# Shared expert of the last four token chunks of layer one, moved behind the routed experts

## The diff under test

Twelve of layer one's sixteen chunks keep their shared expert in the attention stage: `PLAN` gives steps 1, 4, 7 and 8 two chunks and steps 2, 3, 5 and 6 one chunk each, and step 9 none. A step of one chunk puts its three units in places 0, 2 and 4 of the six. The transposed rows of chunks 8 to 15 are kept in the buffers `yt`. The shared expert of chunks 12 to 15 runs in the new `finish`, in the same block as `experts`: their first two chunks are split into high and low parts ahead of the experts, and the matmuls follow the last expert's, in the PSUM banks of the experts. The final sums are in `finish` too. They take turns with the late units on VectorE; the loads go into 3 buffers of `yt` and 10 in the space of the experts' weights; the stores are issued by SyncE, on the queue of the loads, where ScalarE issued them before.

```diff
+LATE = (0, 4)
+
+PLAN = {1: 2, 2: 1, 3: 1, 4: 2, 5: 1, 6: 1, 7: 2, 8: 2, 9: 2}
+assert sum(PLAN[s] for s in range(1, GROUPS + 1)) == CHUNKS - LATE[1]
...
         layer(nc, k, sb, ps, 0, xa, xs_dram, ys_dram, ys_v, w)
-        layer(nc, k, sb, ps, 1, xa, xs_dram, ys_dram, ys_v)
-        combine(nc, k, sb, xa, ys_v, out_v)
+        layer(nc, k, sb, ps, 1, xa, xs_dram, ys_dram, ys_v, out=out_v)
...
+LATE_XT = CHUNKS - 8
+
+
+def late_xt(k, c):
+
+    flat = k.yt[:].rearrange("p c i d -> p (c i d)")
+    return flat[:, (c - LATE_XT) * 512:(c - LATE_XT + 1) * 512]
...
+def unit_at(s, i):
+
+    each = 3 * PLAN[s]
+    first = 3 * sum(PLAN[t] for t in range(1, s))
+    if each == 6:
+        return first + i
+    return first + i // 2 if i % 2 == 0 else None
...
-            second = experts(nc, k, sb, ps, sem, ctx, n, xs, ys, ys_v, ended)
+            second, over = experts(nc, k, sb, ps, sem, ctx, n, xs, ys, ys_v, ended)
+            third = (finish(nc, k, sb, sem, ctx, xa, ys_v, out, over) if n == 1
+                     else None)
...
-                    second[2](dve)
+                    second[2](dve, third and third[2][0])
+                    if third:
+                        third[2][1](dve)
...
+        def unit(m):
+            if m is None:
+                return
+            gates(m)
+            if m % 3 == 0 and 2 <= m // 3 + 1 < shared:
+                low(m // 3 + 1)
+            if m % 3 == 1:
+                outs(m // 3 - 1)
+
...
-            wait(act, gate, c // 2 - 1)
-            wait(act, lo, c - 3)
-            act.activation(xt[c % 4][:], p_t[:], ACT.Copy).then_inc(xtr, 1)
+            if n == 1 and c >= LATE_XT:
+                act.wait_ge(x2r, CHUNKS - 3 + (c - LATE_XT) // 2)
+            else:
+                wait(act, gate, c // 2 - 1)
+                wait(act, lo, c - 3)
+            act.activation(xt_of(c), p_t[:], ACT.Copy).then_inc(xtr, 1)
...
-                    ups(m)
-                downs(m - 2)
+                m = unit_at(s, i)
+                if m is not None:
+                    if i > 0 or s == 1 or not attending:
+                        ups(m)
+                    downs(m - 2)
...
-        for c in range(4):
-            load_y(sp, ys_v, c, k.yt[:, c], k.y_in[n][c])
+        if n == 0:
+            for c in range(4):
+                load_y(sp, ys_v, c, k.yt[:, c], k.y_in[n][c])
...
+        if early:
+            early(dve)
...
-def combine(nc, k, sb, rs, ys, out):
...
+    over = dict(x=p_x, u=p_u, a=p_a, read=[(aa, PAIRS), (xlo, PAIRS), (turned, PAIRS)])
+    return [sync, gpsimd, vector, scalar, tensor], over
...
+def finish(nc, k, sb, sem, ctx, rs, ys, out, over):
+
+    late = LATE[1]
+    first = CHUNKS - late
+    xth = [sb(f"z_xth{r}", [P, 512], F32R, ctx) for r in range(2)]
+    xtl = [sb(f"z_xtl{r}", [P, 512], F32R, ctx) for r in range(2)]
+    sil = [sb(f"z_sil{r}", [P, 512], ctx=ctx) for r in range(2)]
+    gated = [sb(f"z_gated{r}", [P, 3, 512], ctx=ctx) for r in range(2)]
+    p_hg = [over["u"][r // 2][:, r % 2] for r in range(4)]
+    p_z = [over["x"][:], over["a"][:]]
+    names = ("hi", "lo", "up_h", "up", "silu", "aa", "down", "outr", "half", "ysum",
+             "stored")
+    (hi, lo, up_h, up, silu, aa, down, outr, half, ysum, stored) = (
+        sem(f"z_{m}") for m in names)
+    y_in = [sem(f"z_in{c}") for c in range(CHUNKS)]
+
+    def parts(tile):
+
+        flat = tile[:].bitcast(F32)
+        size = 2 * CHUNK * D
+        return [flat[:, r * size:(r + 1) * size].rearrange("p (i d) -> p i d", d=2 * D)
+                for r in range(E * UP // size)]
+
+    buffers = [k.yt[:, 0], k.yt[:, 1], k.yt[:, 2]] + parts(k.w13l) + parts(k.w13h)
+    many = len(buffers)
+
+    def chunk(c):
+
+        return rs[:, c * CHUNK:(c + 1) * CHUNK]
+
+    def sync(sp):
+        for c in range(many):
+            load_y(sp, ys, c, buffers[c], y_in[c])
+        for c in range(CHUNKS):
+            sp.wait_ge(ysum, c + 1)
+            sp.dma_start(out[:, c // 2, c % 2 * CHUNK:(c % 2 + 1) * CHUNK],
+                         chunk(c)).then_inc(stored, 16)
+            if c + many < CHUNKS:
+                load_y(sp, ys, c + many, buffers[c], y_in[c + many])
+        sp.wait_ge(stored, 16 * CHUNKS)
+
+    def low(dve, c):
+        dve.wait_ge(hi, c + 1)
+        wait(dve, up, 3 * (c - 1))
+        dve.tensor_tensor(xtl[c % 2][:], late_xt(k, first + c), xth[c % 2][:].bitcast(F32),
+                          ALU.subtract).then_inc(lo, 1)
+
+    def vector_early(dve):
+        for c in range(2):
+            low(dve, c)
+        for r in range(2):
+            dve.memset(gated[r][96:97, 2], 1.0)
+
+    def vector(dve):
+        def gates(m):
+            c, f = divmod(m, 3)
+            wd = FEAT[f][1]
+            dve.wait_ge(silu, m + 1)
+            dve.wait_ge(up, m + 1)
+            wait(dve, down, m - 5)
+            dve.scalar_tensor_tensor(
+                gated[c % 2][0:wd, f], p_hg[(2 * m + 1) % 4][0:wd],
+                k.sb13[0:wd, 1, f:f + 1], sil[m % 2][0:wd], ALU.add, ALU.mult
+                ).then_inc(aa, 1)
+
+        def outs(c):
+            dve.wait_ge(down, 3 * (c + 1))
+            part = chunk(first + c)
+            dve.scalar_tensor_tensor(
+                part, p_z[c % 2].rearrange("p (i n) -> p i n", n=D), 0.5, part,
+                ALU.mult, ALU.add).then_inc(outr, 1)
+
+        def sums(c):
+            if c >= first:
+                dve.wait_ge(outr, c - first + 1)
+            dve.wait_ge(y_in[c], 16)
+            y = buffers[c % many]
+            dve.tensor_tensor(chunk(c), chunk(c), y[:, :, 0:D], ALU.add).then_inc(half, 1)
+            dve.wait_ge(half, c + 1)
+            dve.tensor_tensor(chunk(c), chunk(c), y[:, :, D:2 * D], ALU.add
+                              ).then_inc(ysum, 1)
+
+        added = 0
+        for m in range(3 * late):
+            gates(m)
+            if m % 3 == 0 and 2 <= m // 3 + 1 < late:
+                low(dve, m // 3 + 1)
+            if m % 3 == 1 and m > 3:
+                outs(m // 3 - 1)
+            if m > 4:
+                sums(added)
+                added += 1
+        outs(late - 1)
+        for c in range(added, CHUNKS):
+            sums(c)
+
+    def high(act, c):
+        wait(act, up, 3 * (c - 1))
+        act.activation(xth[c % 2][:], late_xt(k, first + c), ACT.Copy).then_inc(hi, 1)
+
+    def scalar_early(act):
+        for c in range(2):
+            high(act, c)
+
+    def scalar(act):
+        for m in range(3 * late):
+            f = m % 3
+            wd = FEAT[f][1]
+            act.wait_ge(up_h, m + 1)
+            wait(act, aa, m - 1)
+            act.activation(sil[m % 2][0:wd], p_hg[2 * m % 4][0:wd], ACT.Silu,
+                           bias=k.sb13[0:wd, 0, f:f + 1]).then_inc(silu, 1)
+            if f == 2 and m // 3 + 2 < late:
+                high(act, m // 3 + 2)
+
+    def tensor(pe):
+        def ups(m):
+            c, f = divmod(m, 3)
+            o, wd = FEAT[f]
+            if f == 0:
+                pe.wait_ge(lo, c + 1)
+            for g in range(2):
+                wait(pe, (silu, aa)[g], m - 1)
+                cols = slice(g * SH + o, g * SH + o + wd)
+                products = ((k.sw13h, xth), (k.sw13h, xtl), (k.sw13l, xth))
+                for q, (w_, x_) in enumerate(products):
+                    last = pe.matmul(p_hg[(2 * m + g) % 4][0:wd], w_[:, cols],
+                                     x_[c % 2][:], start=q == 0, stop=q == 2)
+                last.then_inc((up_h, up)[g], 1)
+
+        def downs(m):
+            c, f = divmod(m, 3)
+            wd = 97 if f == 2 else P
+            pe.wait_ge(aa, m + 1)
+            if f == 0:
+                wait(pe, outr, c - 1)
+            for q in range(CHUNK):
+                tok = slice(q * P, (q + 1) * P)
+                last = pe.matmul(p_z[c % 2][:, tok], gated[c % 2][0:wd, f, tok],
+                                 k.sw2[0:wd, f], start=f == 0 and q == 0, stop=f == 2,
+                                 skip_group_check=True)
+            last.then_inc(down, 1)
+
+        for done, value in over["read"]:
+            pe.wait_ge(done, value)
+        for m in range(3 * late + 2):
+            if m < 3 * late:
+                ups(m)
+            if m > 1:
+                downs(m - 2)
+
+    return [sync, None, (vector_early, vector), (scalar_early, scalar), tensor]
```

More of the change, by code:

```diff
@@ L165, in load_y, with bank_users, layer @@
     sp.dma_start(buffer, ys[:, c // 2, c % 2 * CHUNK:(c % 2 + 1) * CHUNK]).then_inc(done, 16)
-def layer(nc, k, sb, ps, n, xa, xs, ys, ys_v, w=None):
+def unit_at(s, i):
[4 more added lines that the diff above has]
+    return first + i // 2 if i % 2 == 0 else None
+def bank_users(shared):
+    pair, before, before_attention, last = {}, {}, {}, [None, None]
+    for s in range(-1, GROUPS + 1):
+        a = s + 1
+        if a < GROUPS:
+            before_attention[a] = tuple(last)
+            last = [("attention", a)] * 2
+        if s < 1:
+            continue
```

(85 more changed lines are left out.)

36 lines of the change are left out of this document (20 added, 16 removed).

## The program it belongs to

```python
x = x + 0.5 * ffn(layernorm(x))
x = x + attn(layernorm(x))      # linear attention, 16 heads of 8, phi(t) = elu(t) + 1
x = x + 0.5 * ffn(layernorm(x))

def ffn(x):
    scores = softmax(x @ gate_w + gate_b)          # 16 experts
    top_vals, top_idx = top_k(scores, 2)
    a = silu(x_e @ w1[e] + b1[e]) * (x_e @ w3[e] + b3[e])      # 176 wide, routed
    y = sum over the two experts of cw * (a @ w2[e] + b2[e])
    z = silu(x @ sw1 + sb1) * (x @ sw3 + sb3) @ sw2 + sb2      # 352 wide, shared
    return y + z
```

## Where the time went without the edit

| | before |
| --- | --- |
| time, median of 3 runs (lowest to highest) | 939.53 us (937.99 to 940.53) |
| span of the profiled execution | 938.3 us |
| PE busy | 789.3 us (84%) |
| GpSimd (POOL) busy | 562.5 us (60%) |
| VectorE (DVE) busy | 582.3 us (62%) |
| ScalarE (ACT) busy | 469.9 us (50%) |
| attention stage with layer one's front | about 440 to 706 us |
| routed experts of layer one, PE's part | about 706 to 893.7 us |
| loads, final sums and stores | 902.7 to 938.3 us |

### Its profile

One profiled execution on the slowest core, in us unless ns is written; L12 is line 12 of the kernel. 1 busy time (PEld: TensorE's weight loads), 2 busy tenths in 40 slices (PEclk: granted clock), 3 DMA queues, 4 the chain that ended last, 5 costly groups with the idle time before them and its releaser, 6 DMA issues. The chain is left out here.

```text
span 938.3 us, 20437 instructions
## 1 busy us (share of the span) xinstructions
PE 789.3 (84%) x5348; PEld 702.2 (75%) x5349; DVE 582.3 (62%) x2162; ACT 469.9 (50%) x969; POOL 562.5 (60%) x585
## 2 busy tenths in 40 slices
PE   3779999994999999963878999999888999999910
PEld 2567788774999999962657777887768999999900
DVE  7567787562555555545667777866644555555536
ACT  4245556531555555533666676765524555555500
POOL 1355777772677777772146677665753777777730
PEclk9979999997999999995989999999999999999955
DMA  6941222132233333325212121111132333333359
GB/s 230 153 98 55 73 69 68 49 89 71 86 104 100 103 101 102 98 71 183 67 40 84 38 92 35 35 35 35 51 100 78 102 101 102 102 106 94 92 184 378
DMA packets 86121, 90.46 MB, mean 96 GB/s; under 512 B 20647, under 2 KB 69677, under 8 KB 86061
## 3 DMA queue, kind: packets, MB, share of 16 engines
q1 hardware_dynamic: 65918, 48.04, 20.4%
q0 software_dynamic: 17408, 35.95, 11.6%
q10 hardware_dynamic: 2736, 5.77, 1.6%
HBM read 47.45 MB, written 44.37 MB: 98 GB/s over the span
## 5 line engine op out<-in xcount | busy, mean ns | idle before, releaser
L421 POOL DMA_INDIRECT xs<-f_xrow,f_slot x256 | 255.3, 997 | 135.5 <-issue 69.6
L1497 POOL DMA_INDIRECT ys<-e_y,xin x144 | 137.9, 958 | 87.5 <-DVE e_y L1534 45.6
L1497 POOL DMA_INDIRECT ys<-e_y,e_x x144 | 137.9, 958 | 43.9 <-issue 42.4
L1628 PE MATMUL e_py<-w,e_at 97*128 (+1 forms) x1152 | 152.2, 274 | 1.5 <-ACT e_at L1560 1.5
L1628 PEld LDWEIGHTS e_py<-w,e_at 97*128 97x128 f32 (+1 forms) x1152 | 139.9, 191 | 2.3 <-issue 2.2
L1522 DVE TENSOR_TENSOR e_a<-e_pu,e_sil 128x352 f32<-128x352 f32 x144 | 75.6, 525 | 97.3 <-ACT e_sil L1554 96.1
L1251 PEld LDWEIGHTS f_pz<-sw,f_gated 128*128 128x128 f32 (+1 forms) x768 | 103.0, 197 | 15.9 <-DVE f_gated L627 5.4
L1554 ACT ACTIVATE e_sil<-e_pu 128x352 f32<-128x352 f32 x144 | 66.8, 464 | 90.3 <-PE e_pu L1600 90.3
L1251 PE MATMUL f_pz<-sw,f_gated 128*128 128x128 f32 (+1 forms) x768 | 104.7, 281 | 3.4 <-DVE xa L637 3.4
L1598 PE MATMUL e_pu<-w13h,e_xth 128*128 x288 | 106.8, 371 | 0.0
L1021 ACT ACTIVATE f_sil<-f_phg,sb 128x512 f32<-128x512 f32 (+1 forms) x96 | 65.2, 684 | 83.0 <-PE f_phg L1237 76.9
(11 more groups left out here) (175 smaller groups left out, 1408.2 us busy)
## 6 DMA issues: line engine op xcount, KB each, us to landing
yt<-ys SPq DMA_DIRECT2D x24, 512.0 KB, 4.9
xin<-xs SPq DMA_DIRECT2D x144, 65.0 KB
e_x<-xs SPq DMA_DIRECT2D x144, 65.0 KB
xs<-f_xrow,f_slot POOLq DMA_INDIRECT x256, 2.3
c_yt<-ys SPq DMA_DIRECT2D x8, 512.0 KB, 11.9
out<-xa ACTq DMA_DIRECT2D x16, 256.0 KB, 8.6
yt<-in_ffn_w SPq DMA_DIRECT2D x32, 88.0 KB
xa<-in_attn_x SPq DMA_DIRECT2D x5, 512.0 KB, 5.4
```

The lines of the kernel that those rows point to most:

```text
L421: pool.indirect_dma_start(xs, bass.IndirectOffsetOnAxis(slot[:, q, i:i + 1], 0), xrow[:, i, :], None).then_inc(done, 16)
L1497: pool.indirect_dma_start(ys, bass.IndirectOffsetOnAxis(xin[r][:, t, D:D + 1].bitcast(I32), 0), y[r][:, t, :], None).then_inc(sent[r], 16)
L1628: last = pe.matmul(p_y[r][:, t * D:(t + 1) * D], at[r][0:rows_, q], w2, start=c == 0, stop=c == 1, skip_group_check=True)
```

## On the chip

The kernel now needs 1.4% more time.

| | before | after |
| --- | --- | --- |
| time, median of 4 runs (lowest to highest) | 939.75 us (937.99 to 940.53) | 951.7 us (950.47 to 953.36) |
| span of the profiled execution | 938.3 us | 950.8 us |
| PE busy | 789.3 us | 806.6 us |
| DVE busy | 582.3 us | 584.3 us |
| POOL busy | 562.5 us | 564.0 us |

The kernel became slower: the ratio is 1.0137, with a 95% interval of 1.0119 to 1.0154. PE does the same number of matmuls (5348) and is busy 17 us longer, so its instructions took longer.

What follows compares the result with a forecast made beforehand. PE was taken to bound the attention stage, with GpSimd next: 939.5 - 18 (thinned steps) + 2 (ahead of the experts) + 4 (end) = 927.5, say 928 us, range 917 to 938.

Steps and rivals of the forecast that it cites:

- 18 us won in the thinned attention steps: Attention stage: four steps losing three shared-expert units each fall from 29.2 us to 24 or 25 us, giving 18 us.
- 2 us lost ahead of the experts: Ahead of layer one's experts: two conversions, two subtractions and two small fills, partly overlapped, add 2 us.
- 4 us at the end: After the last expert matmul: late units, remaining sums and last store take about 49 us instead of 44.6, 4 us more.
- PE sets the pace, and GpSimd is next in line: Attention stage: PE fills the 29.2 us step with hardly a gap; GpSimd needs about 24 us and limits the thinned step.
- the two additions: Costs added to the forecast: 2 us ahead of layer one's experts and 4 us at the end.
- The strongest other way: Chain from GpSimd's power keeps thinned steps' length, PE gives only 4 us, stores lengthen the end by 8: 945 us.

## Looking back

### Why the prediction was wrong

The forecast was 928 us, by 18 us won in the thinned attention steps (steps 2, 3, 5 and 6, which keep three of their six units of the shared expert; steps 1 and 4 are full), 2 us lost ahead of the experts and 4 us at the end. The time was 951.7 us, where the kernel before took 939.75 us.

**The step that failed: PE sets the pace, and GpSimd is next in line.** The prediction took an attention step of 29.2 us, with hardly a gap on PE, counted 7 us of it for three of its six units of the shared expert, and said that a step without these three would fall to 24 or 25 us, the 24 us that GpSimd needs. (Its row began at the second of the four query matmuls; from first to first the step is 29.6 us, which changes little.) The thinned steps took 29.2, 30.0, 28.3 and 31.6 us. A busy engine was taken for the bound. In fact a chain of dependences through all engines has almost the same length: the attention's matmuls, its additions, VectorE's moments, GpSimd's power, VectorE's shift, ScalarE's rows, the transposes, and the queries of the next step behind them in PE's queue. The units of the shared expert had stood in the waits of that chain. Taking out half of them opened gaps on PE. This was shown in three ways. With one VectorE instruction moved, in full steps only, the third step ran at a granted clock of 1.00 and took 27.9 us, with PE busy for 21.8 us of it. With ten matmuls without use in each emptied place, the thinned steps 3, 5 and 6 ran at 1.00 and took 27.9 to 28.7 us, although PE had about 3 us less to do than before. With the moments, the shift and the rows put ahead of the shared expert's work in the thinned steps, and nothing else altered, the kernel took 938.1 us (ratio 1.0021 to the kernel before, against 1.0126 and 1.0137 for the changed kernel), and the thinned steps 25.6 to 28.2 us; part of this gain came with a higher clock. GpSimd was not the limit: its wait for the variances grew from 21.7 to 28.0 us between 515 and 690 us. The sign was to be seen in the profile before: GpSimd waited in every step for VectorE's variances, and what follows its power (shift, rows, transposes) was not priced.

How much the chain alone takes can be estimated. Each thinned step was seen at a clock of 1.00 in one of these executions without the new order: 27.9 us (the second, changed kernel once more), 27.9 (the third, one VectorE instruction moved), 27.9 and 28.7 (the fifth and sixth, ten filling matmuls a place). Together that is 112.4 us, an estimate from different executions. So at full clock about 5 of the forecast 18 us would have come; the lower clock took them back, and the four steps took 119.0 us, where they took 117.8.

The Trainium skill, Perfetto Trace Analysis, section "Identifying the Most-Contended Engine", advises to find the engine with the highest occupancy and to optimise it first; for TensorE it judges the headroom by figures such as the busy share of the weight loads. Here PE was busy for 28.3 of 29.6 us and its weight loads for 23.6, and taking 7 us of its work out of a step returned nothing on balance; what its section "Optimization Strategy" adds, to look at what releases each gap, leads to the chain in the profile after.

**What the prediction did not have: the price of an idle PE.** In the thinned steps the mean granted clock fell from 1.00, which is the level of 2.4 GHz, to between 0.82 and 0.96, so PE stood at the lower level, 1.2 GHz, for part of them. The slow part reaches past the gaps: the first matmuls of the attention in the next step pay. At the start of step 4 the four query matmuls took 3.62 us instead of 1.88, and from their start to the gating it took 5.9 us (574.54 to 580.42) instead of 3.4, on the chain. So full step 4 took 33.2 us instead of 29.6, of which 2.4 us are this. The plainest measurements of it: the third step, work for work the same in two kernels, took 29.97 us at a granted clock of 0.85 and 27.92 at 1.00, and the second step of the changed kernel itself took 29.17 us at 0.96 in one execution and 27.91 at 1.00 in another. With the ten matmuls without use in each of twelve emptied places the kernel was 5 to 6 us faster than without. The Trainium skill, TensorE: Matmul & The Clock Gate, section "What's actually happening", says that the hardware sets this clock by how busy PE has been recently. By that rule work taken out of PE's gaps can cost time, and the runs agree in the main: in step 3 the clock was 0.85 without the filling and 1.00 with it. But it was also 1.00 there without filling, when one VectorE instruction stood elsewhere in the full steps, so the gaps of the step alone do not decide it.

**Also missed: the new order on VectorE in the full steps.** The change rolled the splits and additions of the shared expert into its units, and in the full steps a split of 0.68 us came ahead of the moments of a later group and of the addition that PE waits for; that wait was 1.44 us in step 4, where it was 0.26 us. This split alone put back behind the addition, in three steps, brought the ratio from 1.0126 to 1.0065, about 6 us, of which only about 0.6 us a step is the wait itself. Much of the rest came with a higher clock in steps that the edit does not touch (0.85 to 1.00 and 0.83 to 0.96). How much of a full step's loss is order and how much is clock was not separated further. The change also moved the other split of a full step, from the end of the step before to the step's own first place, ahead of the moments on the chain; no run put that one back in the full steps.

**Right in kind: the two additions.** Splits and fills ahead of the experts were priced at 2 us and took 3.2, since on VectorE nothing of them overlapped with the start of the experts. At the end 4 us were forecast and 1.4 measured; the sums ended as soon after the experts as before (41.1 us against 41.5), and only the last stores came later. The idle time of PE and VectorE there is usable, as forecast.

**The strongest other way was named but priced too low.** It said that the chain from GpSimd's power through the rows and the transposes keeps the thinned steps at their length, and it ended at 945 us, with 4 us still won there and 8 us lost at the end. The chain is what happened, and the 4 us are near the 5 us estimated above at full clock; what it lacked is the clock, which took them back, and the loss came not at the end but from the clock and the order in the attention stage.

The main cause of the outcome: about 28 us of PE's work taken out of the four thinned steps returned nothing on balance (119.0 us against 117.8), because a chain of about 28 us a step sets their length and the lower clock took the little that was left. So what the change adds was left to count: 8.3 us in the steps with unchanged work (lower clock and VectorE's order), 3.2 us ahead of the experts, 1.4 us at the end, 1.2 us in the thinned steps and 0.4 us in the experts, less 2.0 us by which that execution was earlier at the first of these steps. Together that is the 12.5 us between the two profiled spans.

### What to carry to other kernels

Before work is taken out of a stage whose busiest engine is at 95%, follow one period from an instruction to itself through all engines: if that chain is as long as the period, the work sat in its gaps and its removal wins little (here about 5 of 28 us at full clock, an estimate). Work that fills gaps of PE can also hold its clock (in the thinned steps here it was 0.82 to 1.00 without that work, and 0.98 to 1.00 with as much work without use in its place). Putting the links of the chain ahead of other work in each engine's queue, in the steps that lose work, brought the time to within 0.4% of the kernel before. When work is regrouped, compare the order in every engine's queue before and after: one vector instruction of 0.7 us ahead of others cost about 6 us here, over three steps, most of it not in the wait that it lengthened.

### What the runs showed of the hardware

The granted clock fell in thinned steps in which no single wait of PE was longer than 2.7 us. In the third step of the changed kernel, in its second profile (clock 0.85), PE waited 1.82 us and 2.09 us near the end:

```profile
564.93 1.90 PE L1329 MATMUL f_pz<-sw,f_gated 128*128 128x128 f32 x8 [1.82 <-DVE xa L708]
569.89 1.09 PE L1295 MATMUL f_pt<-ident,f_xrow 128*128 128x128 f32 x4 [2.09 <-ACT yt L1077]
```

The first of them was already slow: eight such matmuls took 1.13 us at a clock of 1.00. With the one split on VectorE moved back in the full steps, the same two waits were 1.82 and 2.54 us, and the clock stayed at 1.00. The second step of the changed kernel shows the same in one and the same program: its waits of over 0.6 us were 1.80, 0.62 and 2.54 us in one execution and 1.81, 0.62 and 2.55 us in the other. The first began with four query matmuls in 3.19 us and took 29.17 us (0.96), the second with the same four in 1.88 us and took 27.91 us (1.00). Ahead of the slow one PE had waited 1.91 us for the last addition of step 1, ahead of the fast one 2.56 us. So the clock can differ between two executions with all but the same gaps, and the longer wait does not mean the lower clock. What decides between the two was not found.
